# A four-layer graph kernel: splits of the second layer's weights, logarithms, masks and VectorE's order in the row pairs are moved

### What is the reference?

```python
# layer 0: graph convolution with normalised weights
deg = segment_sum(w, dst_f);  dinv = where(deg > 0, rsqrt(deg), 0)
norm = dinv[src_f] * w * dinv[dst_f]
h = x @ W_conv
agg = segment_sum(h[src_f] * norm[:, None], dst_f) + b_conv
return agg @ W_lin + b_lin

# layer 1: mean of the neighbours
mean = segment_sum(x[src], dst) / maximum(deg, 1.0)[:, None]
h = mean @ W_l + b + x @ W_r
return h * sigmoid(h)

# layer 2, four blocks: conditioned norm, attention over the edges, conditioned norm, two-layer perceptron
y = _cond_layer_norm(x, cond, s1_w[i], s1_b[i], b1_w[i], b1_b[i])
x = x + _sparse_attention(y, src, dst, wq[i], bq[i], wk[i], bk[i], wv[i], bv[i], wo[i], bo[i])
...
# layer 3: two graph attentions, joined, batch norm, relu
```

### What was edited?

- The four high parts and rests of W_l (left) and of W_r (right) get a new order: left 0 and 1, right 0 and 1, left 2 and 3, right 2 and 3. GpSimd makes the rests of left 0 and 1 ahead of the degree power, and the others behind `dinv`. The last two right rests come after the five roots of the norm's variance. Staging slots and waits follow. The first two right weights and `aT` lie elsewhere in `arena1`.
- ScalarE takes the logarithms directly behind the copies of `aT`, and copies the first two left rows among the transposed tiles. The splits of the condition weights move from the pairs to the left rows; SyncE loads the first two of them without waiting for the last transposed tile.
- VectorE finishes the five masks among the left rows. In the pairs its order becomes bias, conditioned norm of two tiles back, mean, entry statistics of one tile back, gate.

```diff
-Q_CONV, Q_LIN, Q_L, Q_R = 0, 1, 2, 2 + KT
+Q_CONV, Q_LIN = 0, 1
+Q_LEFT, Q_RIGHT = (2, 3, 6, 7), (4, 5, 8, 9)
+RING_LEFT = 2
...
-        AT0 = 2 * 2 * HEADS * NP - 2 * NP
-        aT = arena1[:, AT0:AT0 + 2 * NP].rearrange("p (s n) -> p s n", s=2)
+        aT = arena1[:, 0:2 * NP].rearrange("p (s n) -> p s n", s=2)
...
+        WR0 = (BC0 + 2 * P, BC0 + 2 * P + 2 * D, 2 * NT * D, 2 * NT * D + 2 * D)
+        w_r = [arena1[:, at:at + 2 * D].rearrange("p (s n) -> p s n", s=2) for at in WR0]
...
# SyncE
-            sp.wait_ge(big_full, BIG0[f"l1_{NT - 1}"] + 1)
             for it in range(BLOCKS):
                 for i, (w, b, extra) in enumerate(conds):
+                    if it == 0 and i == OUTER:
+                        sp.wait_ge(big_full, BIG0[f"l1_{NT - 1}"] + 1)
                     stage_cond(S_COND + i, w[it], b[it], extra, it)
...
# GpSimd
+            for k in range(2):
+                left_rest(k)
             g.wait_ge(w_up, 1)
             g.tensor_tensor(degs[:, 2, :], degs[:, 1, :], half[:, :], ALU.pow).then_inc(dpow_up, 1)
-            for m in range(2, RING):
-                rest(m, ringpart(m))
+            g.wait_ge(dinv_up, 1)
+            for k in range(2):
+                right_rest(k)
+            for k in range(2, KT):
+                left_rest(k)
             for t in range(NT):
                 rstd_of(LN_L1 + t, NT + t)
-                if t != 2:
-                    k = t - (t > 2)
-                    rest(Q_R + k, [w_r[k][:, i, :] for i in range(2)])
+            for k in range(2, KT):
+                right_rest(k)
+            for i in range(4):
+                rest_cond(S_COND + i, i)
...
# ScalarE
-            for m in range(4, RING):
-                high(m, ringpart(m)[0])
+            for k in range(2):
+                high(Q_RIGHT[k], w_r[k][:, 0, :])
+            for k in range(2, KT):
+                high(Q_LEFT[k], ringpart(RING_LEFT + k)[0])
             act.wait_ge(dinv_up, 1)
...
-            for k in range(2):
-                high(Q_R + k, w_r[k][:, 0, :])
+            act.wait_ge(clamp_up, NT)
+            for t in range(NT):
+                act.activation(mask[:, t, :], mask[:, t, :], ACT.Ln).then_inc(ln_up, 1)
...
             for t in range(NT):
                 turned_relu(BIG0[f"l1_{t}"], NT + t, t)
-                if t == 2:
-                    high(Q_R + 2, w_r[2][:, 0, :])
-                if t == 4:
-                    act.wait_ge(row_full, ROW0["o4"] + 1)
-                    high(Q_R + 3, w_r[3][:, 0, :])
-            for t in range(NT):
-                act.wait_ge(row_full, ROW0[f"z{t}"] + 1)
-                act.activation(zrow[:, 0, t, :], brow(ROW0[f"z{t}"]), ACT.Copy).then_inc(zhi_up, 1)
-            act.wait_ge(clamp_up, NT)
-            for t in MASK_ORDER:
-                act.activation(mask[:, t, :], mask[:, t, :], ACT.Ln).then_inc(ln_up, 1)
+                if t in (1, 2):
+                    high(Q_RIGHT[t + 1], w_r[t + 1][:, 0, :])
+                if t >= 3:
+                    left_high(t - 3)
+            for t in range(2, NT):
+                left_high(t)
+                for i in (2 * t - 4, 2 * t - 3) if t < 4 else ():
+                    high(S_COND + i, condw[:, i, :])
...
# VectorE
-                if t == NT:
-                    left_rest(0)
-            for t in range(1, 3):
-                left_rest(t)
+                if t >= NT:
+                    left_rest(t - NT)
...
+            attention_mask(0)
+            left_rest(2)
+            attention_mask(1)
             u = BIG0["degc"]
             own_sums("degc", rcnt[:, 0, :], big_read)
...
-            for t in range(3, NT):
-                left_rest(t)
+            attention_mask(2)
+            left_rest(3)
+            attention_mask(3)
+            left_rest(4)
+            attention_mask(4)
...
-            attention_mask(0)
-            attention_mask(1)
             for t in range(NT):
                 with_bias(t)
-                if t == 0:
-                    attention_mask(2)
-                else:
-                    entry_stats(t - 1)
-                with_mean(t)
+                if t == 4:
+                    first.turned_rest(0, 1, 0)
+                if t >= 2:
+                    conditioned(t - 2)
                 if t == 3:
                     first.turned_rest(0, 0, 0)
-                elif t >= 1:
-                    conditioned(t - 1)
+                with_mean(t)
+                if t >= 1:
+                    entry_stats(t - 1)
                 gated(t)
-                if t == 3:
-                    first.turned_rest(0, 1, 0)
-                    conditioned(2)
-                if t < 2:
-                    attention_mask(3 + t)
+            conditioned(3)
```

More of the change, by code:

```diff
@@ L146 @@
 First = namedtuple("First", "norm_tile centred scaled turned_rest")
-MASK_ORDER = [3, 4, 0, 1, 2]
 def wide(ap640):
@@ L232, in build @@
         bc_hl = arena1[:, BC0:BC0 + 2 * P].rearrange("p (s n) -> p s n", s=2)
-        AT0 = 2 * 2 * HEADS * NP - 2 * NP
-        aT = arena1[:, AT0:AT0 + 2 * NP].rearrange("p (s n) -> p s n", s=2)
+        aT = arena1[:, 0:2 * NP].rearrange("p (s n) -> p s n", s=2)
         zrow = arena1[:, 0:2 * NT * D].rearrange("p (s k n) -> p s k n", s=2, k=NT)
-        w_r = [arena1[:, 2 * NT * D + 2 * D * k:2 * NT * D + 2 * D * (k + 1)].rearrange("p (s n) -> p s n", s=2) for k in range(KT)]
+        WR0 = (BC0 + 2 * P, BC0 + 2 * P + 2 * D, 2 * NT * D, 2 * NT * D + 2 * D)
+        w_r = [arena1[:, at:at + 2 * D].rearrange("p (s n) -> p s n", s=2) for at in WR0]
         adjc = [[arena2[:, (4 * i + t) * NP:(4 * i + t + 1) * NP] for t in range(4)] + [arena3[:, (8 + i) * NP:(9 + i) * NP]]
@@ L446, in slot @@
                 return (0, 1, STAGE, STAGE + 1, STAGE + 2, 0, 1, 2)[n - S_L3]
-            if n in (Q_R, Q_R + 1):
-                return STAGE + 2 * (n - Q_R)
+            if n in Q_RIGHT[:2]:
+                return STAGE + 2 * Q_RIGHT.index(n)
             return (n - S_COND) % STAGE if n >= S_COND else n % OUTER
@@ L1124, in stage @@
                         sp.wait_ge(big_full, BIG3[f"l3_{NT - 1}"] + 1)
-                elif n == Q_R:
+                elif n in Q_RIGHT[:2]:
                     sp.wait_ge(xb_up, NT)
-                elif n >= OUTER and n != Q_R + 1:
-                    before = n - (STAGE if S_COND <= n else OUTER)
+                elif n >= OUTER:
+                    before = n - (STAGE if S_COND <= n or n in Q_LEFT[2:] else OUTER)
                     sp.wait_ge(split_done, before + 1 + it * S_PERBLK)
@@ L1170, in _ @@
             for k in range(0, KT, 2):
-                for q, w in ((Q_L, a["L1_gnn_W_l"]), (Q_R, a["L1_gnn_W_r"])):
+                for q, w in ((Q_LEFT, a["L1_gnn_W_l"]), (Q_RIGHT, a["L1_gnn_W_r"])):
                     for i in (k, k + 1):
-                        stage(q + i, w[i * P:(i + 1) * P, :])
+                        stage(q[i], w[i * P:(i + 1) * P, :])
             sp.wait_ge(const0, 3)
-            sp.wait_ge(big_full, BIG0[f"l1_{NT - 1}"] + 1)
             for it in range(BLOCKS):
                 for i, (w, b, extra) in enumerate(conds):
+                    if it == 0 and i == OUTER:
+                        sp.wait_ge(big_full, BIG0[f"l1_{NT - 1}"] + 1)
                     stage_cond(S_COND + i, w[it], b[it], extra, it)
@@ L1337, in _, with left_rest, right_rest @@
                         ins.then_inc(hot_w_up, 1)
+            def left_rest(k):
+                rest(Q_LEFT[k], ringpart(RING_LEFT + k))
+            def right_rest(k):
+                rest(Q_RIGHT[k], [w_r[k][:, i, :] for i in range(2)])
+            for k in range(2):
+                left_rest(k)
             g.wait_ge(w_up, 1)
             g.tensor_tensor(degs[:, 2, :], degs[:, 1, :], half[:, :], ALU.pow).then_inc(dpow_up, 1)
-            for m in range(2, RING):
-                rest(m, ringpart(m))
+            g.wait_ge(dinv_up, 1)
[3 more added lines that the diff above has]
+                left_rest(k)
             for t in range(NT):
                 rstd_of(LN_L1 + t, NT + t)
-                if t != 2:
-                    k = t - (t > 2)
-                    rest(Q_R + k, [w_r[k][:, i, :] for i in range(2)])
+            for k in range(2, KT):
+                right_rest(k)
+            for i in range(4):
+                rest_cond(S_COND + i, i)
             def moved_mean(t):
@@ L1354, in _ @@
             for t in range(NT):
-                for i in (2 * t, 2 * t + 1) if t < 2 else ():
-                    rest_cond(S_COND + i, i, behind=LN_FIRST if i == 2 else None)
                 moved_mean(t)
@@ L1516, in _, with left_high @@
                 act.activation(aT[:, 0, h * HALF:(h + 1) * HALF], big[u % NBIG][:, h, 0:HALF], ACT.Copy).then_inc(ahi_up, 1)
-            for k in range(2):
-                high(Q_R + k, w_r[k][:, 0, :])
+            act.wait_ge(clamp_up, NT)
+            for t in range(NT):
+                act.activation(mask[:, t, :], mask[:, t, :], ACT.Ln).then_inc(ln_up, 1)
```

(41 more changed lines are left out.)

### What does the profiler show before the change?

The page is one execution under the profiler, slowest core; times in us unless marked ns, Lnnn a source line. Parts: engine busy times, 40 slices in busy tenths (PEclk is TensorE's granted clock), DMA queues, the critical chain, the costliest instruction groups (busy, mean ns, idle before and its releaser), DMA issues.

```text
span 988.3 us, 18314 instructions
## 1 busy us (share of the span) xinstructions
PE 863.6 (87%) x6780; PEld 754.9 (76%) x6780; DVE 667.2 (68%) x1311; ACT 451.4 (46%) x760; POOL 517.1 (52%) x598
## 2 busy tenths in 40 slices
PE   0799965988999989999989999989999998988787
PEld 0598864776899878898878798978798987764456
DVE  8689977486346577437677526666626767769987
ACT  1277742243456423347623346613346624245564
POOL 6357743144763256664236584317684318638761
PEclk9999997998999999999999999999999999987998
DMA  4000001013220003330001530001531002101121
GB/s 112 23 23 0 0 1 42 25 43 94 77 76 1 1 22 91 97 105 12 1 22 57 128 107 22 1 1 42 153 87 43 1 1 75 32 1 28 41 55 52
DMA packets 49362, 44.34 MB, mean 45 GB/s; under 512 B 6014, under 2 KB 37154, under 8 KB 49300
## 3 DMA queue, kind: packets, MB, share of 16 engines
q1 hardware_dynamic: 47124, 40.20, 14.3%
q10 hardware_dynamic: 2176, 3.32, 1.6%
HBM read 42.04 MB, written 1.33 MB: 44 GB/s over the span
## 4 chain that ended last, share of the span: by engine, by line
PE 60%; DVE 21%; ACT 6%; issue 5%; POOL 2%; DVEq 2%; DMA 2%; SPq 0%; POOLq 0%
PE psum L1568 22%; PE psum L1562 16%; PE psum L1658 10%; PE psum L1586 5%; DVE arena L2009 2%; ACT arena L1424 2%; DVE stats L2153 2%; DVE arena L901 2%; DMA bias<-in_L_gnn_m_b 1%; PE psum L1606 1%; PE psum L823 1%; DVE hot_dst L938 1%; DVEq L2254 1%; DVE acc L1918 1%; DVE hot_dst L2249 1%
## 5 line engine op out<-in xcount | busy, mean ns | idle before, releaser
L1234 POOL TENSOR_SCALAR acc<-acc,rden,flag 128x640 f32<-128x640 f32 x80 | 70.1, 877 | 111.1 <-DVE rden L2005 110.6
L1658 PE MATMUL psum<-ringw,arena 128*128 128x512 f32 x480 | 118.7, 396 | 3.7 <-DVE arena L2017 2.5
L1568 PE MATMUL psum<-arena 128*128 128x384 f32 (+3 forms) x675 | 118.1, 329 | 2.8 <-DVE acc L2370 2.8
L1568 PE MATMUL psum<-ringw,arena 128*128 128x512 f32 (+2 forms) x438 | 104.4, 396 | 13.1 <-DVE arena L1924 7.7
L1568 PEld LDWEIGHTS psum<-arena 128*128 128x128 f32 x675 | 106.5, 192 | 11.1 <-DVE acc L2370 3.5
L1562 PE MATMUL psum<-arena,ringw 128*128 128x320 f32 x768 | 113.3, 309 | 0.0
L1562 PEld LDWEIGHTS psum<-arena,ringw 128*128 128x128 f32 x768 | 112.9, 188 | 0.3
L1658 PEld LDWEIGHTS psum<-ringw,arena 128*128 128x128 f32 x480 | 87.8, 188 | 23.6 <-DVE arena L2017 3.5
L1568 PEld LDWEIGHTS psum<-ringw,arena 128*128 128x128 f32 x438 | 81.3, 216 | 30.8 <-issue 12.9
L1586 PE MATMUL psum<-ident,acc 128*128 128x128 f32 x560 | 81.7, 277 | 19.2 <-DVE acc L1918 15.2
L1562 PE MATMUL psum<-arena 128*128 128x320 f32 x480 | 88.6, 322 | 6.2 <-DVE arena L2009 5.5
(11 more groups left out here) (280 smaller groups left out, 1837.0 us busy)
## 6 DMA issues: line engine op xcount, KB each, us to landing
raw<-in_L_gnn_m_w SPq DMA_DIRECT2D x16, 256.0 KB
xn<-in_L_gnn_m_w SPq DMA_DIRECT2D x16, 256.0 KB
raw<-in_L_gnn_wv SPq DMA_DIRECT2D x8, 256.0 KB
xn<-in_L_gnn_wv SPq DMA_DIRECT2D x8, 256.0 KB
raw<-in_L_gnn_wq SPq DMA_DIRECT2D x8, 256.0 KB
xn<-in_L_gnn_wq SPq DMA_DIRECT2D x8, 256.0 KB
raw<-in_L_gnn_wk SPq DMA_DIRECT2D x8, 256.0 KB
xn<-in_L_gnn_wk SPq DMA_DIRECT2D x8, 256.0 KB
```

What stands on the lines that cost most here:

```text
L1234: g.tensor_scalar(pbuf[:, k % 4, :], pbuf[:, k % 4, :], rden[:, k:k + 1], flag[:, 1, k % NT:k % NT + 1], ALU.mult, ALU.mult).then_inc(pn_u ...
L1568: ins = pe.matmul(to, l, r, start=(i == 0), stop=(i == len(terms) - 1))
L1658: ins = pe.matmul(brow(ROWBLK[f"{name}{t}"]), l, r, start=(pieces[0] + i == 0), stop=(pieces[-1] == KT - 1 and i == len(terms) - 1))
```

### What were the times without the change?

| | |
|---|---|
| time, median of three | 989.17 us (987.87 to 990.7) |
| profiled execution | 990.37 us, span 988.3 us |
| granted TensorE clock, mean | 0.964 |
| TensorE matmuls busy | 863.6 us, 87% of the span |
| VectorE, ScalarE, GpSimd busy | 667.2 (68%), 451.4 (46%), 517.1 us (52%) |
| chain that ended last | TensorE 60%, VectorE 21%, ScalarE 6%, no visible wait 5% |

### What did the forecast say?

A chain through VectorE, ScalarE, GpSimd and TensorE, each in written order, was taken to bound the changed part, with TensorE full behind it. 5.4 + 3.5 + 6.5 = 15.4 us; 989.2 - 15.4 = 973.8, predicted 974 us, range 969 to 981.

### Faster or slower?

Run time went down by 1.5%.

The changed kernel takes 973.62 us (median of four, 972.85 to 976.34) against 989.2 us for the kernel before (four runs, 987.87 to 990.7): the ratio is 0.9847, 95% interval 0.9823 to 0.9871, so 15.6 us or 1.5% faster. The forecast was 974 us, range 969 to 981.

The account below looks back on a forecast made before the run.

Parts of the forecast that it names:

- Degree root: Weight splits moved into GpSimd's idle time ahead of the degree power: ScalarE's load wait goes, aggregation starts about 5.4 us earlier.
- Left rows: Third left product: copying the first left row earlier removes its 2.42 us wait and most lower clock, 3.5 us.
- The clock part: Third left product: most of the 1.5 us lost to lower clock (4.51 against 2.99 us) goes, within the 3.5 us.
- Pairs: Pairs up to value rows: two masks leave VectorE, norm and mean fill its wait; 8.0 us, counted as 6.5 us.
- Given back later: Behind the last pair, bias load and split weights hold the value rows, so 8.0 us of the pairs counts as 6.5.
- Masks among the left rows: The masks fit in VectorE's idle time among the left rows; no separate size given.
- strongest way to a slower kernel: Masks (some 7 us) hold left rows' buffers, later entry statistics delay four tiles by 1.5 us each; about 997; slower 0.03.

### Why was the prediction right, and which of its steps missed?

The measured gain is 15.6 us against 15.4 us forecast. The main cause is that TensorE's waits in the stretch up to layer 2's first product of Q and K went away. In the traces that product starts 15.3 us earlier: 12.2 us of this are time in which TensorE stood; 3.1 us are busy time, for the same matmuls, fewer of which ran at the lower clock. In three parts it was forecast as 5.4, 3.5 and 6.5 us and measured as 4.3, 3.7 and 7.3 us. That the sum met the forecast within 0.2 us is partly luck: a term too large by 1.1 us stood against two too small by 0.2 and 0.8 us, and 0.5 us of the first were the execution's and not the change's. Behind that product the kernels run alike (729.6 us before, 728.8 us after, and 727.9 to 732.1 us over all eight kernels that were traced).

**Degree root: the mechanism right, the term 1.1 us too large.** The forecast had ScalarE held 6.42 us by a weight load which GpSimd's late splits had delayed. With the splits in GpSimd's idle time the aggregation started 5.65 us earlier (148.62 instead of 154.27 us), 0.53 us of which were there ahead of the change; ScalarE's four weight copies ended at 146.6 us (forecast 147.7) and the root was ready at 147.6 us (147.9). The step that missed is that a start was taken for a gain. Behind the aggregation's start VectorE still had four count rests and five clamps to do before it could split the aggregate. Before, it had finished them when the aggregation ended; after, two of the four rests ran beside GpSimd's splits of the left weights, all four took 5.27 instead of 3.02 us, and VectorE became the last one. From the aggregation to the first output row of layer 0 8.42 us became 9.78 us, and 4.29 us of the start were left. With the weight splits moved and nothing else changed the kernel took 985.3 us, 4.2 us less than before. With those GpSimd splits held back until the rests were made, the rests took 3.12 us but the clamps 3.85 us instead of 1.69 us, and the first output row came no earlier.

**Left rows: the wait as forecast, the clock not.** The forecast was that the third left row's product would lose its wait of 2.42 us for a row buffer and most of 1.5 us of lower clock, 3.5 us together; from the first output row to the first right row 3.7 us went. The wait is gone, and ScalarE's early copies of the first two left rows are what took it away: with the weight splits moved alone it was still 1.90 us, and with all of the change but these copies it was 1.90 us again and the kernel took 978.3 us instead of 973.6; 2.2 us of that lie between the first left product and the first right row, and the rest is not shown to come from the copies. The clock part did not go as forecast: the third product ran at full clock (3.02 instead of 4.51 us), but the first took 4.13 instead of 3.06 us, at a granted clock of 0.70, so the two together gave back 0.4 us. Where that spell falls is luck: in three other kernels with the early copies (one with VectorE's old order, one with that and the masks back, one with two weight splits held back) no left product was slow, and the same stretch took 27.6 us instead of 29.1.

**Pairs: right in direction, with a cause left out.** The forecast named VectorE's new order and two masks that leave the pairs (three stood in the loop and two directly ahead of it), and said 6.5 us; the stretch from the first right row to the first product of Q and K shrank from 63.2 to 55.9 us. With VectorE's old order put back and all else as changed, it took 59.1 us and the kernel 977.4 us, 3.8 us more, so the order is about half. The left-out cause is in the other half: the splits of the condition weights, which also left the pairs. Two of them on GpSimd took 2.98 us and held one of VectorE's additions for 1.66 instead of 0.69 us. The masks worked in two ways: they were VectorE's time (0.5 and 0.8 us each), and they stretched the root on GpSimd that the same loop waits for, 1.14 instead of 0.55 us. It was wrong to suppose, when the experiments were set up, that they lay in a wait and cost nothing. With the old order and the masks back VectorE reached the fifth tile's mean row 3.5 us later than with the old order alone, with the old order and the condition splits back 2.7 us later. But up to Q and K that was 0.7 us and nothing, and only with both back, and the logarithms in their old place, 4.0 us.

**Given back later: forecast, and half of it so.** The forecast took 1.5 us off the pairs for what would come back, and named the bias load and the split weights as what would hold the value rows. By VectorE's pace through the pairs 9.1 us were won (43.4 us became 34.3), and 7.3 us were left at Q and K, so 1.8 us came back. The split weights did it: at the end of the pairs TensorE waited 2.62 us for GpSimd's splits of the value weights, which stand behind the entry of the fourth tile in ScalarE's and GpSimd's lists; the value row then took 4.29 instead of 2.89 us, at a granted clock of 0.66. The bias load held nothing: VectorE's first addition of that bias waited for TensorE's product.

**Masks among the left rows: nearly free, as forecast.** There, too, they met GpSimd's condition splits, and one took 1.79 instead of 0.83 us; it held the last left row, and TensorE waited 0.36 us for that. The forecast's strongest way to a slower kernel, masks that hold the row buffers and entry statistics later by the conditioned norm, did not come: the conditioned norm (1.5 us) fell into time in which VectorE had stood for GpSimd's root and ScalarE's entry (1.57 to 1.67 us idle for each tile with the old order alone put back), and the last three pairs ran without a wait.

**What stays open.** How the pairs' gain divides is only roughly known. The order is worth 3.8 us by the medians, 3.2 us up to Q and K and 2.3 us by VectorE's pace. That the masks alone, or the condition splits alone, make the whole kernel slower is not shown: the medians rose by 2.9 and 3.7 us, but the runs overlap (977.1 to 978.3 us with the old order alone, 977.7 to 982.9 us with the masks, 974.9 to 982.4 us with the condition splits), and in the traces most of the difference lies outside the pairs. No kernel was run with masks, logarithms or condition splits back under the new order, and none with the logarithms alone put back.

### What carries over to other kernels?

Where engines wait in a ring, an operation put behind another engine's answer should have independent work in front of it: moving 1.5 us of VectorE's work for each tile into a wait of about 1.6 us for GpSimd and ScalarE made the kernel 3.8 us faster without removing an instruction. When one input of a join is made earlier, cost the other input as well, and cost it beside the work that the change puts next to it; here 1.4 of 5.7 us were lost that way. Move GpSimd's splits to where VectorE is idle, not merely to where GpSimd is: beside VectorE's count rests and clamps both engines took longer here. And find where in the trace a difference of medians lies before giving it to an edit.

### What did the runs show of the hardware?

- **GpSimd and VectorE hold each other up.** A single count rest took 0.82 us alone and 1.89 us beside a split, and the split 1.85 instead of 1.27 us. Clamps with one input were held as well (3.85 instead of 1.69 us for four). The Trainium skill, SBUF — State Buffer, section "Who interferes with whom", states that the two share one pair of ports under an exclusive lock, that a VectorE instruction with two SBUF inputs contends with a GpSimd instruction that reads SBUF, and that `tensor_scalar` can contend in its two-port modes. By that rule the count rests and the masks' second step contend, and the traces agree (1.89 and 1.79 us beside a split, 0.82 and 0.83 us without). The clamps are `tensor_scalar`; no run shows in which mode they ran, only that they were held. The page also says that DMA does not contend with an engine; the trace agrees: a count rest took 1.89 us with no transfer running and a split beside it, and another took 0.8 us with a load running and GpSimd idle.
- **A spell of lower clock moves from run to run.** A product of twelve matmuls takes 3.0 us at a granted clock of 1.00 and 4.1 to 4.6 us at 0.63 to 0.70, which is mostly the lower level of 1.2 GHz in place of 2.4. It hit the third left product in the kernel before, the first one in the changed kernel and in the kernels with the weight splits alone, with the late copies and with the condition splits back, and none in the other three. Between the pairs and Q and K each of the eight traces has one such spell: in the last pair where TensorE had waited longest for it, and otherwise in the first or the last value row. Waits of 3.40 to 3.53 us ahead of the last pair were followed by 7.64 to 8.55 us for its 27 matmuls (granted clock 0.72 to 0.82), in all four kernels that had them; behind a wait of 2.70 us they took 6.31 us at 1.00. So stretches of two traces are only comparable to about 1.5 us unless the clock is read with them.
